# Attention's side tasks dealt out by dates, and the largest hyperbolic scores spread by DMA

**Trace summary.** How to read it: one execution, slowest core, us unless ns; L and a number is a source line. 1 busy time by engine, 2 the same in 40 slices (tenths; PEclk the granted TensorE clock), 3 DMA queues, 4 the chain that set the end, 5 groups by cost and what they waited for, 6 DMA issues and landing times. The chain is left out here.

```text
span 3581.6 us, 43770 instructions
## 1 busy us (share of the span) xinstructions
PE 2740.7 (77%) x15484; PEld 1190.2 (33%) x15484; DVE 2478.4 (69%) x4407; ACT 2818.6 (79%) x3164; POOL 2031.7 (57%) x1434
## 2 busy tenths in 40 slices
PE   6777688888867788876788788778888765678776
PEld 3445332222213232221222222122222212567665
DVE  6888678877735878874488777547888733565562
ACT  4566489989998989989999989999998995343441
POOL 4555356766766666666767657676676762120221
PEclk9888789899878998898899898888989977877876
DMA  3355710202005030110403002040000004001100
GB/s 89 115 138 134 174 21 2 52 10 38 13 2 85 4 49 12 29 24 2 75 13 49 12 4 49 2 75 13 19 4 4 5 2 134 24 18 53 47 24 24
DMA packets 140458, 147.01 MB, mean 41 GB/s; under 512 B 49105, under 2 KB 118353, under 8 KB 140241
## 3 DMA queue, kind: packets, MB, share of 16 engines
q1 hardware_dynamic: 140240, 144.22, 18.2%
HBM read 91.76 MB, written 52.43 MB: 40 GB/s over the span
## 5 line engine op out<-in xcount | busy, mean ns | idle before, releaser
L1436 DVE TENSOR_REDUCE b_mxp<-b_side 128x1 f32<-128x512 f32 (+3 forms) x1600 | 900.8, 606 | 240.9 <-PE b_side L1156 117.6
L1308 POOL TENSOR_TENSOR b_EH<-b_A 128x1024 f32<-128x1024 f32 (+3 forms) x320 | 521.1, 1639 | 820.8 <-DVE b_A L1448 820.4
L1241 ACT ACTIVATE b_E<-b_score 128x1024 f32<-128x1024 f32 x960 | 845.5, 897 | 175.3 <-PE b_score L1118 97.5
L1323 POOL TENSOR_TENSOR b_A<-b_A,b_M 128x1024 f32<-128x1024 f32 (+3 forms) x320 | 674.7, 2125 | 13.2 <-ACT b_A L1268 13.1
L1448 DVE TENSOR_SCALAR b_A<-b_side 128x512 f32<-128x512 f32 (+1 forms) x640 | 381.5, 633 | 259.8 <-PE b_side L1169 256.3
L1138 PE MATMUL b_out<-b_E,b_V 128*17 128x512 f32 (+3 forms) x3840 | 525.2, 622 | 1.2 <-ACT b_E L1241 1.2
L1409 DVE TENSOR_TENSOR b_A<-b_A,b_EH 128x1024 f32<-128x1024 f32 (+3 forms) x160 | 339.7, 2160 | 100.2 <-ACT b_EH L1249 100.1
L1156 PE MATMUL b_side<-b_KS,k_QS 102*128 102x512 bf16 (+3 forms) x800 | 288.7, 382 | 139.4 <-DVE b_mxp L1436 108.3
L1313 POOL TENSOR_TENSOR b_A<-b_A,b_EH 128x1024 f32<-128x1024 f32 (+3 forms) x160 | 388.5, 2448 | 7.0 <-ACT b_EH L1249 7.0
L1262 ACT ACTIVATE b_A<-b_A,k_eps_dis,k_root 128x1024 f32<-128x1024 f32 (+1 forms) x320 | 351.8, 1155 | 0.0
L1273 ACT ACTIVATE b_A<-b_A 128x2048 f32<-128x2048 f32 (+3 forms) x160 | 265.0, 1656 | 13.1 <-POOL b_A L1328 7.7
(11 more groups left out here) (230 smaller groups left out, 4906.7 us busy)
## 6 DMA issues: line engine op xcount, KB each, us to landing
parts<-a_TS SPq DMA_DIRECT2D x32, 768.0 KB
k_QS<-parts SPq DMA_DIRECT2D x120, 128.0 KB
b_QS<-parts SPq DMA_DIRECT2D x72, 128.0 KB
v_dram<-a_V SPq DMA_DIRECT2D x16, 544.0 KB, 3.0
b_V<-v_dram SPq DMA_DIRECT2D x16, 544.0 KB, 4.7
a_X<-x SPq DMA_DIRECT2D x16, 512.0 KB, 6.6
y_dram<-b_YT SPq DMA_DIRECT2D x64, 128.0 KB, 2.0
c_Y<-y_dram SPq DMA_DIRECT2D x16, 512.0 KB, 6.8
```

Of the source, the lines that this page charges most:

```text
L1241: a.activation(E[:, n % 2, 2 * half:2 * half + 2, c0:QT], score[half][:, :, c0:QT], ACT.Exp).then_inc(e_ready, 1)
L1308: g_.tensor_tensor(hyp_tile(EH, n, half), x, x, ALU.mult).then_inc(sq_done, 1)
L1323: ins = g_.tensor_tensor(x, x, M[:, hh, c0:QT], ALU.subtract)
L1436: v.tensor_reduce(mxp[:, j * G + h, c:c + 1], src[:, 0:wide], AX_X, ALU.min if g == HYP_G else ALU.max).then_inc(side_free, 1)
```

**Timings so far.**

| what | number |
| --- | --- |
| time, median of 3 runs | 3573.96 us (3569.93 to 3581.12) |
| the profiled execution: time, span | 3583.43 us, 3581.6 us |
| busy: TensorE, VectorE, ScalarE, GpSimd | 2740.7, 2478.4, 2818.6, 2031.7 us |
| granted TensorE clock, mean | 0.858 |
| all transfers | 147.01 MB |
| store y_dram<-b_YT, 128 KB, issue to landing (median) | 2.0 us |
| load c_Y<-y_dram, 512 KB, issue to landing (median) | 6.8 us |

**Computes.**

```python
def _hyp_attn(q, k, v, curv):
    eps = 1e-06
    tq = jnp.sqrt(1.0 / curv + jnp.sum(q * q, axis=-1, keepdims=True))
    tk = jnp.sqrt(1.0 / curv + jnp.sum(k * k, axis=-1, keepdims=True))
    inner = jnp.einsum('bhtd,bhsd->bhts', q, k) - tq * jnp.swapaxes(tk, -1, -2)
    arg = jnp.maximum(-curv * inner, 1.0 + 1e-07)
    dis = jnp.sqrt(1.0 / curv) * jnp.arccosh(arg)
    scores = 1.0 / (eps + dis) + _causal_bias(q.shape[-2], k.shape[-2], q.dtype)
    return jnp.einsum('bhts,bhsd->bhtd', jax.nn.softmax(scores, axis=-1), v)
...
outs.append(_sdpa(q[:, :N1], k[:, :N1], v[:, :N1], 1.0 / math.sqrt(HD)))
outs.append(_hyp_attn(q[:, N1:N1 + N2], k[:, N1:N1 + N2], v[:, N1:N1 + N2], curvature))
...
outs.append(_sdpa(qn, kn, v[:, N1 + N2:], math.sqrt(HD)))
...
x = x + _layernorm(attention(_layernorm(x)))
x = x + _layernorm(experts(_layernorm(x)))
```

**Modification.**

1. `side_plan` no longer deals out up to a constant share. For every slot it computes the least share of ScalarE's estimated time at which all tasks still to be dealt out are done three slots before their dates, and deals out that much.
2. "spread" (four tasks for each of 16 query tiles, each with four products against the identity and one 128 x 512 copy to M) is replaced by "turn" (one transpose of the 128 x 16 largest scores and one 16 x 128 copy to MT), a store of MT to DRAM, and a load into M that repeats it over the 128 partitions, issued one slot after the turn.
3. GpSimd's first subtraction of a query tile waits for that load. The load waits until GpSimd has done the subtractions of the query tile before.
4. In the short chain for the largest scores, VectorE's addition of 1e-6 becomes the bias of ScalarE's logarithm.

```diff
--- before.py
+++ after.py
@@ -72,8 +72,8 @@
 STEPS, TIGHT = (0, 2, 3, 5, 6, 8, 9), (0, 1, 2, 2, 3, 4, 5)
 
 
-SIDE_SHARE, EARLY_US, EARLY = 0.87, 3.0, 6
-TAKE_US, ADD_US, CHUNK_US, CHUNK_COL, SPLIT_US, MISC_US = 0.68, 1.5, 0.17, 1.04e-3, 0.3, 0.69
+SPARE = 3
+TAKE_US, ADD_US, CHUNK_US, CHUNK_COL, SPLIT_US, MISC_US, TURN_US = 0.68, 1.5, 0.17, 1.04e-3, 0.3, 0.69, 0.3
 
 ROWS_LATER = 6
 ACT_US, ACT_COL, TABLE_US = 0.18, 0.83e-3, 2.6
@@ -163,11 +163,10 @@
     for b in range(B):
         for qt in range(NQT):
             m = (b * NU + UNITS.index((qt, 0))) // 2
-            s = where["inverse1", m - 1] + 5 if m else where["inverse0", 0] - 3
-            assert s + 1 <= where["inverse0", m]
-            for h in range(G):
-                flow[s + h // 2].append(("spread", b, qt, h))
-                load[s + h // 2] += MISC_US
+            s = where["inverse1", m - 1] + 4 if m else where["inverse0", 0] - 3
+            assert s + 4 <= where["inverse0", m] or not m
+            flow[s].append(("turn", b, qt))
+            load[s] += TURN_US
             chain[b, qt] = s - chain_steps(b, qt)[-1]
     ends = []
     for b in range(B):
@@ -194,17 +193,34 @@
                 if g != HYP_G:
                     some += [("split", b, g, qt)] + [("rows", b, g, qt, hp) for hp in range(MAX_HEADS[g] // 2)]
                 tiles.append((due, g, stack_ready(b, g, qt), some))
-    s, left = 0, EARLY_US
-    split_at = {}
+    time = [scalar_time(passes, s) for s in flow]
+
+    def share(s, work):
+
+
+        most, done = 0.0, 0.0
+        busy, whole, at = 0.0, 0.0, s
+        for due, us in sorted(work):
+            done += us
+            while at <= max(due - SPARE, s):
+                busy, whole, at = busy + load[at], whole + time[at], at + 1
+            most = max(most, (done + busy) / whole)
+        return most
+
+    def work_of(tile, first=0):
+        return tile[0], sum(task_time(t) for t in tile[3][first:] if t[0] != "rows")
+
+    s, split_at = 0, {}
+    left = share(0, [work_of(t) for t in tiles]) * time[0] - load[0]
     while tiles:
         ready = [t for t in tiles if t[2] <= s]
         if not ready:
             s += 1
-            left = SIDE_SHARE * scalar_time(passes, s) - load[s]
+            left = share(s, [work_of(t) for t in tiles]) * time[s] - load[s]
             continue
         tile = min(ready, key=lambda t: t[:2])
         tiles.remove(tile)
-        for task in tile[3]:
+        for i, task in enumerate(tile[3]):
             if task[0] == "rows":
                 at = split_at[task[1:4]] + ROWS_LATER + task[4]
                 flow[at].append(task)
@@ -212,7 +228,7 @@
                 continue
             while left <= 0:
                 s += 1
-                left += (EARLY_US if s < EARLY else SIDE_SHARE * scalar_time(passes, s)) - load[s]
+                left += share(s, [work_of(tile, i)] + [work_of(t) for t in tiles]) * time[s] - load[s]
             assert s <= tile[0], (task, s, tile[0])
             flow[s].append(task)
             if task[0] == "split":
@@ -222,7 +238,7 @@
 
 
 U = 4
-BANKED = ("chunk", "rows", "spread", "untranspose", "take")
+BANKED = ("chunk", "rows", "turn", "untranspose", "take")
 
 
 def build_constants(nc, ctx, d):
@@ -860,7 +876,7 @@
 
 NTILE = B * NG * NQT
 MSPLIT = 5
-HYP_DVE, HYP_ACT = 5, 5
+HYP_DVE, HYP_ACT = 4, 5
 
 
 def block_attend(nc, k, d):
@@ -918,6 +934,7 @@
         mres = sb("mres", [P, JB * G])
         mparts = sb("mparts", [P, 2, JB * G, 3], BF16)
         mhyp = sb("mhyp", [P, NT, G])
+        MT = sb("MT", [G * JB, P])
         hw = sb("hw", [P, 2, NT, G])
 
         KS = k["KS"] + [sb(f"KS{i}", [P, G, T], BF16) for i in range(2, NG)]
@@ -935,6 +952,7 @@
             sem, ["s_ready", "e_ready", "x_ready", "pv_done", "pvh_done", "os_ready", "side_ready",
                   "side_free", "banks_filled"])
         storing = sem("storing")
+        m_stored, m_loaded = sem("m_stored"), sem("m_loaded")
         rz_ready, split_step, least_done, hyp_dve, hyp_act, mask_step = map(
             sem, ["rz_ready", "split_step", "least_done", "hyp_dve", "hyp_act", "mask_step"])
         sq_done, root_done, sum_dve, sum_pool, ln2_done, ln3_done, rec_done, sub_done = map(
@@ -1001,6 +1019,19 @@
                     sp.dma_start(
                         d["y_dram"][b, qt * QT:(qt + 1) * QT, 64 * g:64 * g + 64].rearrange("(j p) c -> p j c", p=P),
                         YT[:, tile % 2, :, :]).then_inc(y_stored[tile % 2], 16)
+
+                def store_largest(b, qt):
+                    sp.wait_ge(side_free, bank_of["turn", b, qt] + 1 + TWO)
+                    sp.dma_start(d["m_dram"][b * NQT + qt, :, :], MT[:, :]).then_inc(m_stored, 16)
+
+                def load_largest(b, qt):
+
+                    n = b * NQT + qt
+                    sp.wait_ge(m_stored, 16 * (n + 1))
+                    if n:
+                        sp.wait_ge(sub_done, 2 * (b * NU + UNITS.index((qt, 0))))
+                    sp.dma_start(M[:, :, :].rearrange("p h t -> p (h t)"), d["m_dram"][n, :, :].rearrange(
+                        "a t -> (a t)").partition_broadcast(P)).then_inc(m_loaded, 16)
 
                 for i in range(2):
                     sp.sem_inc(y_stored[i], 16)
@@ -1081,6 +1112,11 @@
                     for task in flow[s]:
                         if task[0] == "untranspose":
                             store(task[1])
+                        elif task[0] == "turn":
+                            store_largest(*task[1:])
+                    for task in flow.get(s - 1, []):
+                        if task[0] == "turn":
+                            load_largest(*task[1:])
                 for i in range(2):
                     sp.wait_ge(y_stored[i], 16 + 16 * (NTILE // 2))
 
@@ -1178,13 +1214,12 @@
                                 c = (x * JB + j) * P
                                 ins = t.transpose(out[:, :].bitcast(BF16)[96:99, c:c + P],
                                                   mparts[:, m % 2, j * G + 2 * hp + x, :], k["identb"][:, :])
-                    elif task[0] == "spread":
-                        _, b, qt, h = task
+                    elif task[0] == "turn":
+                        _, b, qt = task
                         pe.wait_ge(hyp_act, (b * NQT + qt + 1) * HYP_ACT)
-                        for j in range(JB):
-                            ins = t.matmul(out[:, j * P:(j + 1) * P],
-                                           mhyp[:, qt * JB + j, h:h + 1].to_broadcast([P, P]), k["ident"][:, :],
-                                           start=True, stop=True)
+                        ins = t.transpose(out[0:G * JB, 0:P],
+                                          mhyp[:, qt * JB:(qt + 1) * JB, :].rearrange("p j h -> p (j h)"),
+                                          k["ident"][:, :])
                     else:
                         tile = task[1]
                         pe.wait_ge(os_ready, tile + 1 + TWO)
@@ -1227,10 +1262,11 @@
                         act.wait_ge(hyp_dve, n + 3)
                         a.activation(w1, w1, ACT.Ln).then_inc(hyp_act, 1)
                     elif part == 5:
-                        act.wait_ge(hyp_dve, n + 5)
-                        a.activation(w1, w1, ACT.Ln).then_inc(hyp_act, 1)
+                        act.wait_ge(hyp_dve, n + 4)
+                        a.activation(w1, w1, ACT.Ln, bias=k["eps_dis"][:, :]).then_inc(hyp_act, 1)
                         act.wait_ge(hyp_act, m + 4)
-                        a.activation(mhyp[:, j, :], w1, ACT.Exp, scale=-1.0).then_inc(hyp_act, 1)
+                        by_head = mhyp[:, j, :].rearrange("p j h -> p (j h)").rearrange("p (h j) -> p j h", h=G)
+                        a.activation(by_head, w1, ACT.Exp, scale=-1.0).then_inc(hyp_act, 1)
 
                 def exp_plain(s):
                     n, half = s // 2, s % 2
@@ -1317,7 +1353,7 @@
                     b, qt, kb = hyp_unit(n)
                     hh, c0 = slice(2 * half, 2 * half + 2), first_query(qt, kb)
                     if kb == 0:
-                        pool.wait_ge(side_free, bank_of["spread", b, qt, G - 1] + 1 + TWO)
+                        pool.wait_ge(m_loaded, 16 * (b * NQT + qt + 1))
                     pool.wait_ge(rec_done, n + 1)
                     x = hyp_tile(A, n, half)
                     ins = g_.tensor_tensor(x, x, M[:, hh, c0:QT], ALU.subtract)
@@ -1400,8 +1436,6 @@
                         dve.wait_ge(hyp_act, m + 3)
                         v.tensor_tensor(w1, w1, k["root"][:, :].unsqueeze(1).to_broadcast([P, JB, G]),
                                         ALU.mult).then_inc(hyp_dve, 1)
-                        dve.wait_ge(hyp_dve, n + 4)
-                        v.tensor_scalar(w1, w1, 1e-6, None, ALU.add).then_inc(hyp_dve, 1)
 
                 def add_root(n):
                     dve.wait_ge(root_done, n + 1)
@@ -1452,11 +1486,11 @@
                         v.tensor_copy(QS[q_at[b, g]][96:99, 2 * hp:2 * hp + 2, qt * QT:(qt + 1) * QT],
```

(9 more changed lines are left out.)

**Outcome.** New time over old: 0.9753, so faster.

The changed kernel takes 3487.55 us (median of 4 runs, 3484.94 to 3487.88) against 3574.97 us before (median of 4): a ratio of 0.9753, 95% interval 0.9736 to 0.977, so 87 us or 2.5% less. The profiled execution has a span of 3486.1 us, and that is 95.5 us less than the one before. All of it lies in attention: ScalarE's first exponential of plain scores still starts at 417 us, the last one now at 2890 us instead of 2986 us.

What follows compares the result with a forecast made beforehand. The prediction took ScalarE to bound attention, losing 173 us to waits for TensorE's scores. Its terms, 30 + 15 - 3 = 42 us less, gave 3532 us, between 3490 and 3566.

Steps and rivals of the forecast that it cites:

- What bounds attention: In attention ScalarE is the bound; nearly all it loses is 173 us waiting for TensorE's scores, delayed by side tasks awaiting banks.
- Removing the spreads: Taking the spreading off TensorE and VectorE spares ScalarE some 2 us of starving per burst, about 30 us in all.
- Evening out: Side tasks spread evenly over attention: 2 or 3 us less per stretch, more at the dense start, about 15 us.
- What was added: Turn, copy, store and broadcast load per tile, some 9 us, fit within six slots; the first tile may cost 3 us.
- The strongest way to the other side: Tasks finish close to their dates, so scores wait some 3 us at each of 32 dates: 3625 us; slower had chance 0.09.

**Why the direction was right and the size was not.**

**The main cause.** The time fell by 87 us, from 3575.0 to 3487.6, mainly because TensorE reaches each next score product sooner: ScalarE's waits for scores went from 173 to 95 us. What did it is the lower level of the plan in its dense slots, 0.81 of ScalarE's estimated time in place of 0.87: cut into 24 groups of 40 slots, the fifteen groups planned at that level became 82 us shorter. The dealing by dates alone took 66 us off; a mere constant of 0.81 in place of 0.87, beside the transfers, gave a kernel 62 us faster than the one before. That VectorE's pace sets these waits is shown by halving its reductions and nothing else: 330 us less of VectorE, 89 us less of time, waits for scores from 173 to 91 us. How the lower level acts is argued: TensorE takes its work in order, before the scores come side tasks that need a bank which VectorE must empty first, and a VectorE planned less full has room to recover from a long instruction. One such case was followed in the trace (an addition of 3.37 us on VectorE, TensorE held at a bank for 3.23 us, then a wait of 2.92 us on ScalarE). The sum of the holds doesn't show it, for TensorE's weight loads for side tasks waited for VectorE's reductions nearly as long after as before (before, then after):

```profile
PEld b_side L1156 <- DVE b_mxp L1436: 539.9, 854, 4.7
...
PEld b_side L1192 <- DVE b_mxp L1470: 524.8, 792, 4.7
```

**What bounds attention.** The forecast read ScalarE as the bound and its wait for TensorE's scores as the one loss worth naming, with TensorE held at banks as the reason. The first two held (the wait is 173 of the 215 us that ScalarE idled in attention); the third fits the halved reductions but, as said, was followed only in one place. The Trainium skill's page "Perfetto Trace Analysis" (Identifying the Most-Contended Engine) says to optimize the engine with the highest occupancy first; here that was ScalarE at 79%, while less work for VectorE, at 69%, gave 89 us; no run shortened ScalarE's own work. What the Trainium skill says on the same page, in Optimization Strategy, to take the gaps of the engine that one optimizes for and ask which semaphore ends them, leads the right way here: ScalarE's gap ends at TensorE's scores, and TensorE's waits before side tasks end at VectorE's reductions.

**Removing the spreads, forecast at 30 us.** This term was a fair size for a kernel in which nothing else moves and wrong for the change. With the transfers in and all other tasks kept in their slots the kernel took 36 us less, part of which may be the shorter chain (below). With the transfers and the old dealing it took no less than before (3585 us, ratio 1.0014 with an interval from 0.9997 to 1.003), because the planner fills each slot up to a share: what the spreads left free went to tasks moved up, 1453 of 1680, and the fifteen dense groups of slots were still planned at 0.86 on average. The forecast missed that a constant share turns removed work into earlier work. With the least-share dealing it counts again, for there removed work lowers the share itself, from 0.83 to 0.81 in the dense groups; the ratio to the kernel before goes from 0.9815 with the dealing alone to 0.9753 with both, some 22 us more.

**Evening out, forecast at 15 us: the step that failed.** It measured 66 us alone. The forecast compared ScalarE's idle time in a stretch of 300 us with much VectorE work (30 us) and in one with little (22 us) and took 2 or 3 us a stretch as the worth of evening them. Its own working doesn't give 15 us: 2 or 3 us in each of eight stretches are 16 to 24 us before the start is counted. But that slip is small beside 66 us, and the view was wrong twice. First, each light stretch of 300 us mixes slots planned at 0.87 with slots planned at 0.3, so the means hide the contrast. Cut by the plan's slots, the profiled execution before lost 3 to 12 us to waits for scores in each group of 40 slots planned at 0.86 to 0.89, and 0 to 4 us in those at 0.30 to 0.34. Second, the loss does not grow in proportion to the load: in the fifteen dense groups a plan lower by 7% (0.87 to 0.81 on average) halved the waits for scores, from 126 to 61 us, and the dealing by dates alone, which plans them at 0.83, brought them to 80 us.

**What was added, forecast at 3 us for the first tile.** Nothing of it shows. The store lands in 1.4 us and the load in 5.0 us, against some 9 us expected for both, and GpSimd has no wait for the load in the trace.

**What the forecast left without a price.** VectorE's addition of 1e-6 becomes a bias on ScalarE, and the short chain for the largest scores starts one slot earlier in all query tiles but the first. ScalarE's waits for VectorE in that chain fell from 15.5 to 3.7 us, in the changed kernel and in each kernel that has the transfers. No run tried this alone, so how much of the 22 and 36 us above belongs to it is not shown.

**The strongest way to the other side.** Tasks that finish close to their dates were to make scores wait, up to 3625 us (3 us at each of 32 dates less the 42 us won is 54 us more than before, so rather 3628). The longest wait for scores after the change is 3.4 us, against 4.6 before, and the sum is lower; the dates did not bite at a share of 0.81 with three slots to spare.

**The range.** It ended at 3490 us, 2.5 us above the measured time: it allowed for twice the sum, but the evening-out term alone was off by more than four times.

**What to carry to other kernels.**

Where an engine that feeds the bound works in order through buffers that a third engine empties, look at how close to full that third engine is planned in the dense stretches, not at its average: here planning it at 0.81 in place of 0.87 was worth some 67 us beside the transfers, and cutting more than a third of its reductions 89 us. Before removing work from such a plan, ask what the planner does with the room; if it fills up to a constant share, removal buys nothing until the share is lowered too. And price such a change from groups as fine as the plan's own, since long windows average dense and empty slots into nearly the same number.

**What the runs showed of the hardware that was not expected.**

Taking work from TensorE lowered its clock. With half of the products, and VectorE and the plan unchanged, the granted clock in attention fell from 0.88 to 0.83, and it ate part of the relief: the products lost 136 us, TensorE as a whole 56 us. In the kernel before, the two longest waits of ScalarE for scores (4.62 us at 756, 4.44 us at 1230) both ended a stretch of 7 or 8 us in which the clock was granted at about half:

```profile
749.00:756.00 7.00, 6.25 (x29) 1.30 (x28) 2.38 (x6) 2.77 (x3) 0.00 (x0) 0.50 0.01 2
...
1223.00:1231.00 8.00, 7.56 (x28) 1.21 (x26) 3.13 (x7) 3.56 (x4) 0.23 (x1) 0.53 0.01 2
```

The clock does not explain the result, though: over attention it was granted at 0.88 before and 0.87 after. But it has a larger part in what is left. Waits for scores that ended a stretch of 8 us granted below 0.75 on average were 55 of 173 us before and are 47 of 95 us after; all others fell from 118 to 48 us.
